# Four-layer convolution on one core: edge columns taken from a kept copy at half 21, other order of loads, stores and shifted rows

## What was changed

Diagonal stage:
- VectorE copies the first six columns of every row of all 16 units into the tile `stats` (called `edge_taps`), once all units are padded; the edge products read this copy, and run after half 21 instead of half 7. The loads wait for the copy (`edge_kept`) instead of the edge products.
- Unit 14 of the next image is loaded into slot 18, which is no longer a staging slot, so it goes with unit 15's load ahead of the wait. The third staging slot is slot 15, and the order of the staging slots is `TURN_STAGE`.
- The constant term (`flat_diagonal`) runs ahead of half 0 instead of behind it.
- The lower first shifted rows of the next image are issued by ScalarE ahead of half 30, and no longer by SyncE between the stores.

Before the loop:
- The 16 loads of image 0 are issued by SyncE and ScalarE, eight each, instead of by GpSimd. SyncE's four constants of `consts_in` are issued behind its eight loads; the four wide ones are issued by ScalarE behind its own.
- Both engines' first shifted rows are issued after all 16 units are padded. VectorE still waits for `consts_in` ahead of its first statistics.

```diff
K = 4
 HALVES = 2 * UNITS
 SLOTS = 25
-RAW_SLOTS = (20, 21, 22, 23, 24, *range(6, UNITS), 19)
-FIRST_SLOTS = (5, 4, 3, *(16, 17, 18) * 4)
+RAW_SLOTS = (20, 21, 22, 23, 24, *range(6, UNITS - 1), 18, 19)
+FIRST_SLOTS = (5, 4, 3, *(16, 17, 15) * 4)
 PAD = 4
 WP = 518
 LEAN = 3
...
 RING = 3
 RING_SLOTS = (16, 17, 18)
 CAPTURE_SLOTS = (21, 22, 19)
-STAGE_SLOTS = (16, 17, 18)
+STAGE_SLOTS = (16, 17, 15)
 STAGES = len(STAGE_SLOTS)
+TURN_STAGE = (0, 1, 0, 2, 1, 0, 2, 1, 0, 2, 1, 0, 2, 1, 0, 2)
 EARLY = (0, 1, 2, 3, 4)
 EARLY_AT = (1, 3, 5, 7, 9)
 ARRIVAL = (15, 14, 13, 12, 11, 10, 9, 8, 7, 6, 5)
...
 BLOCK_AT = ((4, 0), (2, 6))
 EDGE_AT = ((3, 0), (1, 5))
 DIAGONAL_COLS = 8 * Q
-EDGE_AFTER = 7
+EDGE_AFTER = 21
+EDGE_TAPS = 6
 EDGE_COLS = 4 * UNITS + len(SEAM_REPLACES)
 SCRATCH = 4096
 GROUP_EPS = 1e-5
...
         tiny = sb("tiny", [P, 2 * EXPERTS + 1])
         stats = sb("stats", [P, UNITS, K, 6])
         raw_stats = sb("raw_stats", [P, UNITS, K, 6])
+        edge_taps = stats
         raw_mean = sb("raw_mean", [P, 1])
         agg = sb("agg", [P, 2])
         early_agg = sb("early_agg", [P, 2])
...
             return image[:, slot, :, :].rearrange("p k w -> p (k w)")
 
         def stage_rows(turn):
-            return slot_run(STAGE_SLOTS[turn % STAGES])[:, 0:K * W]
+            return slot_run(STAGE_SLOTS[TURN_STAGE[turn]])[:, 0:K * W]
+
+        def first_lower(img, u):
+            return img * (LAYERS * HALVES) - HALVES + (2 * ORDER.index(FIRST_SLOTS[u] - 1) + 2)
 
         def padded_level(img, layer, units):
             return img * UNITS + (UNITS if layer == 0 and units > len(EARLY) else units)
...
                 sp.dma_start(rows_of(shifted(layer, u), 0 + Q, Q),
                              rows_of(native(layer, u + 1), 0, Q)).then_inc(lower_in[ring_of(u)], DMA)
 
-            def first_rows(following, u):
-
-                level = sp.to_reg(following * (LAYERS * HALVES) - HALVES + (2 * ORDER.index(FIRST_SLOTS[u] - 1) + 2))
-                sp.wait_ge(filled, 1)
-                sp.wait_ge(conv_done, level)
-                next_rows(following, 0, u)
-
             def capture(img, layer):
 
                 level = sp.to_reg(img * UNITS + 1)
...
                              edge_all[:, :]).then_inc(edge_out, DMA)
 
             sp.wait_ge(filled, 1)
+            for u in (*EARLY, *ARRIVAL)[0::2]:
+                sp.dma_start(slot_run(native(0, u)), dram_unit(x, 0, u)).then_inc(first_in[u], DMA)
             sp.dma_start(group_avg[:, :, :], averages).then_inc(consts_in, DMA)
             sp.dma_start(tiny[:, :], small).then_inc(consts_in, DMA)
             sp.dma_start(expert_w[:, :, :], experts).then_inc(consts_in, DMA)
             sp.dma_start(w12_in[:, :], w12).then_inc(consts_in, DMA)
-            sp.dma_start(eye_sq[:, :], eye_square).then_inc(wide_in, DMA)
-            sp.dma_start(w3_in[:, :], w3).then_inc(wide_in, DMA)
-            sp.dma_start(inside_sb[:, :, :, :, :], inside).then_inc(wide_in, DMA)
-            sp.dma_start(eye_dg[:, :], eye_diagonal).then_inc(wide_in, DMA)
+            sp.wait_ge(padded[0], UNITS)
             for u in range(RING):
                 next_rows(0, 0, u)
 
...
                             capture(img, layer)
                     end_rows(img, layer)
                 for turn in range(UNITS):
-                    if 12 <= turn < 12 + RING:
-                        with sp.If(img < N_IMG - 1):
-                            first_rows(img + 1, turn - 12)
                     store(img, turn)
                     if turn == EDGE_AFTER // 2:
                         store_edges(img)
...
 
             def reflect_raw(c, u):
 
-                level = pool.to_reg(c * DMA + DMA)
+                level = pool.to_reg(c * DMA)
                 pool.wait_ge(filled, 1)
                 pool.wait_ge(raw_in[u], level)
                 reflect_unit(u)
...
 
             def first_rows(following, u):
 
-                level = pool.to_reg(following * (LAYERS * HALVES) - HALVES + (2 * ORDER.index(FIRST_SLOTS[u] - 1) + 2))
+                level = pool.to_reg(first_lower(following, u))
                 pool.wait_ge(filled, 1)
                 pool.wait_ge(conv_done, level)
                 next_rows(following, 0, u)
...
             nc.gpsimd.memset(minus_half[:, :], -0.5).then_inc(filled, 1)
             pool.wait_ge(filled, 1)
             for u in (*EARLY, *ARRIVAL):
-                pool.dma_start(slot_run(native(0, u)), dram_unit(x, 0, u)).then_inc(raw_in[u], DMA)
-            for u in EARLY:
-                reflect_raw(0, u)
+                pool.wait_ge(first_in[u], DMA)
+                reflect_unit(u)
             for u in range(RING):
                 next_rows(0, 0, u)
-            for u in ARRIVAL:
-                reflect_raw(0, u)
             pool.wait_ge(var_eps_done, 1)
             nc.gpsimd.tensor_tensor(root[:, :], var_eps[:, :], minus_half[:, :], ALU.pow).then_inc(root_done, 1)
 
...
                 pool.wait_ge(level_done, level)
                 for n, u in enumerate([UNITS - 1, 0, 1, *range(UNITS - 2, 1, -1)]):
                     level_unit(img, n, u)
-                    if n == 2:
+                    if n in (2, 3):
                         with pool.If(img < N_IMG - 1):
-                            load_after(img, ARRIVAL[0], LAST - 1, HALVES - 1)
+                            load_after(img, ARRIVAL[n - 2], LAST - 1, HALVES - 1)
                 with pool.If(img < N_IMG - 1):
                     level = pool.to_reg(img + 1)
                     pool.wait_ge(filled, 1)
-                    pool.wait_ge(edge_conv, level)
-                    for i, u in enumerate(ARRIVAL[1:]):
+                    pool.wait_ge(edge_kept, level)
+                    for i, u in enumerate(ARRIVAL[2:]):
                         load_after(img, u, LAST, 2 * ORDER.index(native(0, u) - 1) + 1)
-                        if i >= 2:
-                            reflect_raw(img + 1, ARRIVAL[i - 2])
+                        if i >= 1:
+                            reflect_raw(img + 1, ARRIVAL[i - 1])
                     for u in range(RING):
                         first_rows(img + 1, u)
                     for u in ARRIVAL[-3:]:
...
                 nc.scalar.activation(stage_half(turn, 2 * m, 2), psum[:, n % TURNS, :, :].rearrange("p h w -> p (h w)"), ACT.Identity,
                                      bias=offset[:, 0:1], scale=1.0).then_inc(out_done, 1)
 
+            def first_rows(following, u):
+
+                level = act.to_reg(first_lower(following, u))
+                act.wait_ge(filled, 1)
+                act.wait_ge(conv_done, level)
+                level = act.to_reg(padded_level(following, 0, u + 2))
+                act.wait_ge(filled, 1)
+                act.wait_ge(padded[0], level)
+                act.dma_start(rows_of(shifted(0, u), 0, Q),
+                              rows_of(native(0, u), 0 + Q, Q)).then_inc(lower_in[ring_of(u)], DMA)
+                act.dma_start(rows_of(shifted(0, u), 0 + Q, Q),
+                              rows_of(native(0, u + 1), 0, Q)).then_inc(lower_in[ring_of(u)], DMA)
+
             def edge_halves(img):
 
                 level = act.to_reg(img + 1)
...
                                                 bias=offset[P - Q:P, i + 1:i + 2], scale=1.0)
                 last.then_inc(edge_done, 1)
 
+            act.wait_ge(filled, 1)
+            for u in (*EARLY, *ARRIVAL)[1::2]:
+                act.dma_start(slot_run(native(0, u)), dram_unit(x, 0, u)).then_inc(first_in[u], DMA)
+            act.dma_start(eye_sq[:, :], eye_square).then_inc(wide_in, DMA)
+            act.dma_start(w3_in[:, :], w3).then_inc(wide_in, DMA)
+            act.dma_start(inside_sb[:, :, :, :, :], inside).then_inc(wide_in, DMA)
+            act.dma_start(eye_dg[:, :], eye_diagonal).then_inc(wide_in, DMA)
             act.wait_ge(top_done, 1)
             nc.scalar.activation(expd[:, :], logits[:, :], ACT.Exp, bias=top[:, 1:2], scale=1.0,
                                  accum_out=total[:, 0:1]).then_inc(exp_done, 1)
...
                 act.wait_ge(offset_done, level)
                 for n in range(HALVES):
                     turn = n // 2
-                    if n % 2 == 0 and turn >= STAGES:
-                        level = act.to_reg(img * (out_uses(turn % STAGES) * DMA) + turn // STAGES * DMA)
+                    if n % 2 == 0:
+                        b = TURN_STAGE[turn]
+                        uses = TURN_STAGE[:turn].count(b)
+                        if uses > 0:
+                            level = act.to_reg(img * (out_uses(b) * DMA) + uses * DMA)
+                            act.wait_ge(filled, 1)
+                            act.wait_ge(x_out[b], level)
+                        else:
+                            with act.If(img > 0):
+                                level = act.to_reg(img * (out_uses(b) * DMA))
+                                act.wait_ge(filled, 1)
+                                act.wait_ge(x_out[b], level)
```

(38 more changed lines are left out.)

## What the kernel has to compute

```python
# x: (8, 16, 512, 512) float32
x = x + _L0_conv_ref(_gn(x), ...)   # layer 0: 3x3, reflect padding, kernel mixed per image
                                    # from 3 experts by softmax(mean(x) @ fc_w.T + fc_b)
x = x + _L1_conv_ref(_gn(x), ...)   # layer 1: 3x3, circular (written with FFTs)
x = x + _L2_conv_ref(_gn(x), ...)   # layer 2: 3x3, circular
x = x + _L3_conv_ref(_gn(x), ...)   # layer 3: 5 taps along the diagonal, zero padding

def _gn(v, G=8, eps=1e-5):          # group norm over 2 channels x 512 x 512
    g = v.reshape(B_, G, C_ // G, H_, W_)
    m = jnp.mean(g, axis=(2, 3, 4), keepdims=True)
    s = jnp.var(g, axis=(2, 3, 4), keepdims=True)
    return ((g - m) / jnp.sqrt(s + eps)).reshape(v.shape)
```

## Where the time went without the edit

| | before |
|---|---|
| median of three runs | 3271.92 us |
| profiled execution, own time | 3270.29 us |
| span in its profile | 3268.6 us |
| TensorE busy | 2811.5 us (86%) |
| VectorE / ScalarE / GpSimd busy | 1459.2 / 1149.6 / 687.2 us |
| mean granted TensorE clock | 0.942 of full |
| chain that ended last | PE 80%, DMA 7%, issue 6%, DVE 4% |
| L861 diagonal matmuls | 499.4 us busy, 101.4 us idle before them |
| L878 edge matmuls | 15.5 us busy, 24.8 us idle before them |

### One profiled run, no edit

One profiled execution on the slowest core, in us unless ns is written; L12 is line 12 of the kernel. 1 busy time (PEld: TensorE's weight loads), 2 busy tenths in 40 slices (PEclk: granted clock), 3 DMA queues, 4 the chain that ended last, 5 costly groups with the idle time before them and its releaser, 6 DMA issues.

```text
span 3268.6 us, 123552 instructions
## 1 busy us (share of the span) xinstructions
PE 2811.5 (86%) x51470; PEld 1305.7 (40%) x51470; DVE 1459.2 (45%) x2600; ACT 1149.6 (35%) x1099; POOL 687.2 (21%) x2122
## 2 busy tenths in 40 slices
PE   0999869998699987999869998799987999779997
PEld 0354423555235432345324453233632445324453
DVE  5544345444445434444344453444534445344431
ACT  0433333423334233333333333333333333433334
POOL 2222212212122121221212212122121221212211
PEclk9999989999899998999989999899998999989998
DMA  7767487764877648777587675866767766687645
GB/s 262 210 185 193 157 316 206 194 188 162 315 191 204 198 172 310 184 193 214 201 280 181 179 227 214 266 181 173 215 244 248 183 177 198 274 242 182 164 123 208
DMA packets 115312, 687.63 MB, mean 210 GB/s; under 512 B 30976, under 2 KB 31616, under 8 KB 34048
## 3 DMA queue, kind: packets, MB, share of 16 engines
q0 software_dynamic: 56320, 339.54, 34.8%
q1 hardware_dynamic: 58368, 339.46, 34.0%
HBM read 137.01 MB, written 134.49 MB: 83 GB/s over the span
## 4 chain that ended last, share of the span: by engine, by line
PE 80%; DMA 7%; issue 6%; DVE 4%; ACT 1%; POOL 1%; DVEq 0%; SPq 0%; another core or an unknown queue 0%; ACTq 0%; POOLq 0%
PE psum L832 67%; PE psum L861 11%; DMA out<-image 4%; DMA image<-x 2%; DVE early_agg L631 1%; ACT image L514 1%; DVE stats L627 1%; DVE stats L626 1%; ACT image L530 1%; PE psum L878 0%; PE psum L960 0%; PE psum L935 0%; POOL root L368 0%; DMA image<-image 0%; DVE square_w L697 0%
## 5 line engine op out<-in xcount | busy, mean ns | idle before, releaser
L832 PE MATMUL psum<-image,square_w 64*32 64x512 f32 x40960 | 2259.9, 599 | 96.0 <-issue 64.3
L832 PEld LDWEIGHTS psum<-image,square_w 64*32 64x32 f32 x40960 | 1073.3, 107 | 1245.7 <-issue 1213.0
L514 ACT ACTIVATE image<-psum,square_offset 128x1024 f32<-128x1024 f32 x768 | 857.4, 1116 | 1613.4 <-PE psum L832 1410.7
L626 DVE BATCH_NORM_STATS2 stats<-image 128x6 f32<-128x512 f32 x768 | 533.1, 694 | 1169.7 <-ACT image L514 1168.7
L861 PE MATMUL psum<-image,diagonal_w 64*32 64x512 f32 x8192 | 499.4, 631 | 101.4 <-issue 72.1
L627 DVE BATCH_NORM_STATS2 stats<-image 128x6 f32<-128x512 f32 x768 | 519.5, 676 | 0.0
L407 POOL DMA_DIRECT2D image<-image x360 | 178.5, 496 | 1576.6 <-PE psum L832 847.1
L609 DVE BATCH_NORM_STATS2 raw_stats<-image 128x6 f32<-128x512 f32 x512 | 315.4, 680 | 335.6 <-DMA image<-x 321.2
L530 ACT ACTIVATE image<-psum,offset 128x1024 f32<-128x1024 f32 x232 | 251.1, 1112 | 381.6 <-DMA out<-image 182.3
L861 PEld LDWEIGHTS psum<-image,diagonal_w 64*32 64x32 f32 x8192 | 174.4, 111 | 400.7 <-issue 399.8
L409 POOL DMA_DIRECT2D image<-image x360 | 177.3, 492 | 20.3 <-issue 18.1
(11 more groups left out here) (81 smaller groups left out, 454.7 us busy)
## 6 DMA issues: line engine op xcount, KB each, us to landing
image<-image SPq DMA_DIRECT2D x752, 259.0 KB, 5.2
image<-image POOLq DMA_DIRECT2D x744, 259.0 KB, 5.2
image<-x POOLq DMA_DIRECT2D x128, 1036.0 KB, 11.1
out<-image SPq DMA_DIRECT2D x128, 1024.0 KB, 12.0
image<-image SPq DMA_DIRECT2D x16, 194.2 KB, 5.5
image<-image POOLq DMA_DIRECT2D x16, 194.2 KB, 4.3
image<-image POOLq DMA_DIRECT2D x32, 64.8 KB, 4.5
image<-image SPq DMA_DIRECT2D x16, 64.8 KB, 6.3
```

Of the source, the lines that this page charges most:

```text
L514: nc.scalar.activation(image[:, u, 2 * m:2 * m + 2, at:at + W], psum[:, n % 4, :, :], ACT.Identity, bias=square_offset[:, :], scale=1.0).t ...
L626: nc.vector.bn_stats(stats[:, u, 2 * m, :], image[:, u, 2 * m, at:at + W])
L832: last = nc.tensor.matmul(psum[Q * cg:Q * cg + Q, n % 4, h, :], *p[t], start=(t == 0), stop=(t == taps(layer) - 1), tile_position=(SIDE * ...
```

## Expected

The prediction took DMA to bound the first seven diagonal stages; -49 us at boundaries, -2 us for the last image and +20 us before the loop gave -31 us, 3241 us, with 3244 us likeliest and a range of 3216 to 3270 us.

## Measured

The edit cost 0.96% of the run time.

The changed kernel takes 3303.89 us (median of four runs, 3296.59 to 3304.96), against 3271.05 us for the kernel before in its four runs: a ratio of 1.0096, with a 95% interval of 1.008 to 1.0112. It is slower by about 33 us where 3244 us, faster by 27 us, was forecast.

What follows compares the result with a forecast made beforehand.

Steps and rivals of the forecast that it cites:

- DMA paces the first seven diagonal stages and idles ahead of the edge products: First seven diagonal stages: DMA, not TensorE, sets the pace; loads waiting for edge products leave about 8 us unused per stage.
- Seven us per stage from that gap, 49 us in all: Diagonal stages: the change recovers 7 of the 8 us of unused DMA time at each of seven boundaries, 49 us.
- The constant term ahead of half 0: Diagonal stage: running the constant term earlier lets the stores begin some 3 us sooner.
- ScalarE's issues, 6 x 0.55 = 3.3 us, cancelled by a store that lands earlier: Diagonal stage's end: six ScalarE issues cost 3.3 us before last evictions and exponential; booked even with the awaited store's relief.
- The wait of the next image's first product behind its weights neither grows nor shrinks: Boundary to the next image: the 6.26 us without a named wait before its first product was assumed to stay unchanged.
- The slower outcome that the prediction also named: Boundaries: 3.3 us of issues and late rows land fully, DMA gains only 3 us; about 3294 us; slower given 0.12.
- The loss before the loop, 20 us: Before the loop: constants behind eight loads land near 45 us, delaying VectorE's first statistics; 20 us lost once.
- The last image, 2 us: Last image's diagonal stage, which has no loads: may gain 2 us.

## Review

### Why the prediction was wrong

The kernel went from 3271 to 3304 us where 3244 us was forecast. The main cause is that ScalarE was made to issue six transfers just ahead of its last two evictions and the exponential that the next image's weights wait for. With these issues given back to SyncE and all else as changed, the kernel took 3272.7 us, 31 us less; with them alone put into the kernel before, it took 3304.8 us, 32 us more than the 3272.3 us of that kernel in the same runs. Beside it, the gain of the diagonal stages was half of the one forecast. A third part, the loss before the loop from constants queued behind eight loads, was in the forecast with 20 us; with the constants ahead of the loads too, the time fell by another 28 us to 3244.5 us. That last kernel, with both faults taken out, is called the mended kernel here. A boundary is the time from a diagonal stage's first product to the next image's first product, the mean of seven; "after the stage's first product" counts from the same point.

**DMA paces the first seven diagonal stages and idles ahead of the edge products: right that the place of the edge products costs, the share of the loads in it not shown.** With the edge products behind half 7 and the loads tied to them again, the mended kernel went from 3244.5 to 3270.4 us, 25.9 us more. The DMA share between 395 and 405 us was 0.71 there and 0.94 at the same place in the mended kernel. But TensorE also stands still among edge products behind half 7 (24.1 us in eight stages, against 2.4), and the last stage, which has no loads, lost 3.1 us, as much as a boundary. How much of a boundary's 3.1 us is the loads' was not tried.

**Seven us per stage from that gap, 49 us in all: about right at the statistics, and half of it lost behind them.** The next image's last statistics did come 6.6 us earlier after the stage's first product (70.4 instead of 77.0). But the first product of the head stands on TensorE behind the last halves, which wait for evictions and so for stores. At the first boundary the aggregate was done at 477.72 us (475.83 + 1.89) and the product on it ran only at 481.64. In the mean of seven this wait was 3.5 us, and 0.15 us before. So the last step on the logits came only 3.0 us earlier (81.2 instead of 84.2). With ScalarE free, the boundary was 3.3 us shorter than before (93.08 against 96.35), 23 us for seven instead of 49. I had followed the loads to their end and let the stores end earlier with them. Part of the wait is the clock: the last half of that first stage took 3.32 us at a granted clock of 0.57, mostly the lower of the two levels (1.2 GHz), after TensorE had stood still for 3.09 us; in the kernel before the last half took 1.95 us at all seven boundaries. The constant term ahead of half 0 was to let the stores begin 3 us sooner; the first store was issued 8.0 us after the stage's first product instead of 8.4 (means of seven).

**ScalarE's issues, 6 x 0.55 = 3.3 us, cancelled by a store that lands earlier: this is the step that failed, and it turned the sign.** The store's part was right in size. The issues stand behind the same wait for a store as the last evictions. With ScalarE's issues alone put into the kernel before, they began 80.9 us after the stage's first product, where the evictions had begun at 83.7: the store came 2.8 us earlier. It is the issues that were mis-sized. They took 10.6 us there (9.5 to 11.8 at the seven boundaries) and 10.9 us in the changed kernel (9.5 to 12.4). So in the changed kernel the last evictions began at 87.9 us, and at 80.2 with the issues back on SyncE. The exponential came 8.7 us after the step that makes its input (89.9 against 81.2 us after the stage's first product), where it had been 1.5 us (85.7 against 84.2).

The 0.55 us is what SyncE's issues took in the median over the whole run (0.51 and 0.59 us). ScalarE's issues had medians of 1.8 and 2.0 us. The profile before had a sign of this at the end of the same stage, in the last two of SyncE's six:

```profile
442.90 0.55 SPq L256 DMA_DIRECT2D image<-image  x1
443.50 0.59 SPq L258 DMA_DIRECT2D image<-image  x1
...
447.82 0.52 SPq L256 DMA_DIRECT2D image<-image  x1
448.39 0.59 SPq L258 DMA_DIRECT2D image<-image  x1
...
452.83 1.31 SPq L256 DMA_DIRECT2D image<-image  x1
454.19 2.63 SPq L258 DMA_DIRECT2D image<-image  x1
```

The DMA share alone does not tell the two kinds apart. It was 1.01 around the four short issues and 1.04 around the two long ones, though the engines moved 424 GB/s in the first stretch and 306 in the second (the last three numbers of a row are granted clock, DMA share and GB/s):

```profile
440.00:450.00 10.00, 7.34 (x128) 2.63 (x128) 5.02 (x10) 4.30 (x5) 1.97 (x4) 1.00 1.01 424
452.00:457.00 5.00, 2.84 (x64) 0.98 (x56) 2.75 (x5) 1.77 (x2) 1.77 (x8) 1.00 1.04 306
```

What makes an issue long stays open; that ScalarE was held by them is shown. The Trainium skill, Perfetto Trace Analysis, in the section on the DMA instruction of the HWDGE kind, says that such a record holds the wait for the descriptor generator and the generating, not the transfer, and that the sequencer is free for its next instruction only at the record's end. This trace agrees: ScalarE's eviction starts at 493.54 us, 0.17 us after the last record's end. The Trainium skill, DMA: Bandwidth & Descriptors, section "Issuing engines are not separate DMA queues", calls the time that a sequencer needs to start a transfer usually small relative to the DMA itself. SyncE's 0.51 us against a median of 5.1 us to landing agrees; ScalarE's 1.8 to 2.0 us against 6.6 us are no longer small, and they decide here.

**The wait of the next image's first product behind its weights neither grows nor shrinks: wrong, but it softened the blow.** From the head's last group of products to the first of layer 0 it was 6.9 us before, 4.6 us after and 6.7 us with the issues back on SyncE (from start to start, means of seven). Of 7.2 us that the head won by giving ScalarE its time back, 5.1 arrived.

**The slower outcome that the prediction also named** was this mechanism, with 3.3 us a boundary lost to the issues and a gain of only 3 us, so 3294 us. The mechanism and the 3 us were the right ones (3.3 measured); the issues got too little, as their length was taken from the median of the whole run.

**The loss before the loop, 20 us: right.** It was 22.8 us (layer 0 at 98.55 instead of 75.74). The constants landed near 49 us, where 45 was estimated, and 64 statistics then ran without a gap for 38 us. With the constants issued first, layer 0 started at 71.51 us.

**The last image, 2 us: right in kind.** It gained 3.0 us, and lost as much when the edge products were put back behind half 7.

That the mended kernel takes 3244.5 us, nearly the time forecast, is a coincidence of sums. The forecast had 49 us of boundaries, 2 us of the last stage and 20 us of loss in it. The mended kernel gained 24 us at the boundaries (96.35 to 92.85), 3 us in the last stage and 4 us before the loop, and its layers 0 to 2 came out 5 us longer.

### What to carry to other kernels

Take the length of a DMA issue from the very moment where it will stand, not from a median of the run nor from a stretch with the same DMA share, and do not place issues on an engine ahead of work that something critical waits for: with the same six late transfers the kernel took 3256.8 us when SyncE issued them and 3303.9 us when ScalarE did. Small transfers that an engine waits for go ahead of the large loads on the same queue, unless the wait itself can be moved. And an earlier last load is worth only what the next engine's queue lets through: ask which instruction stands ahead of the one that uses it.

### What the runs showed of the hardware

- Six transfers of 259 KB within SBUF in a row, issued at the end of a diagonal stage, took 12.4 us to issue on ScalarE and 14.4 us on SyncE at the first boundary, 1.6 to 3.3 us each but for ScalarE's first. ScalarE's first took 0.55 to 0.60 us at all seven boundaries and its second 1.98 to 3.36 us, although only the first was ahead of it on its queue. In the kernel before, four such issues on SyncE took 0.52 to 0.59 us at a DMA share of 1.01. So neither the engine nor a share of 1.0 sets the length, and what does stays open.
- Behind eight loads of 1036 KB, which SyncE issued in 4.37 us, the first small issue took 0.50 us, the one of the `tiny` tile of 3.5 KB 3.67 us, and the next 4.28. The length does not follow the size of what is issued.
- TensorE's first product of layer 0 started 0.96 us after the head's last group of products had started in the first image (97.59 to 98.55 us), but 4.6 to 7.2 us after it at the later ones (means of the seven kernels), where the profile mostly names no wait. The gap was shortest, 4.6 and 4.8 us, in the changed kernel and in the kernel before with ScalarE's issues added, where the head ended last. It wasn't tried what it waits for, and it stays open.
